# Attention and routed-expert block on one core: first products ahead of the scales, first x block in four transfers, a broadcast copy moved to ScalarE, exponential's table loaded ahead

## The edit

Four things change. (1) The first block's product 0 stands in TensorE's order ahead of the first transpose for the scales, product 1 between the two transposes, and products 2 and 3 behind the second; the groups with the embeddings keep their place behind them. (2) The first x block is loaded by four transfers of 128 tokens, each with a semaphore of its own that its `bn_stats` waits for; on VectorE the split of the first weights moves behind the first two low parts of x, and the last two low parts move ahead of the reductions of the weights. On ScalarE the first two high parts of x move ahead of the first weights. (3) The copy of the maximum over 128 columns moves from VectorE to ScalarE. (4) The half-precision identity is made in `project` instead of at the start of `attend`, where an exponential of one column stands now.

```diff
...
@@ -169,6 +169,7 @@
         rel_lo_done = sem("p_rel_lo_done")
         eps_done = sem("p_eps_done")
         x_loaded = [sem(f"p_x_loaded{i}") for i in range(2)]
+        x_first_loaded = [sem(f"p_x_first_loaded{t}") for t in range(TPB)]
         norm_step = sem("p_norm_step")
         dev_done = sem("p_dev_done")
         turned = sem("p_turned")
@@ -230,7 +231,8 @@
                     sp.dma_start(x_in[p][:, :, :], x_t[bass.ds(tb * B, B), :].rearrange("(t p) c -> p t c", p=P)) \
                       .then_inc(x_loaded[p], 16)
 
-                load_x(0, 0)
+                for t in range(TPB):
+                    sp.dma_start(x_in[0][:, t, :], x_t[t * P:(t + 1) * P, :]).then_inc(x_first_loaded[t], 16)
                 sp.dma_start(ident[:, :], ident_in).then_inc(small_loaded, 16)
                 sp.dma_start(rel_raw[:, :], rel_t).then_inc(small_loaded, 16)
                 for i in range(3):
@@ -370,9 +372,17 @@
                             pe.wait_ge(w_lo_done, 1)
                         elif idx % HEADS == 0:
                             pe.wait_ge(w_lo_rest_done, idx // HEADS)
-                        if idx == 1:
+                        if tb or not 2 <= idx < RING:
+                            product(tb, p, idx)
+                        if tb == 0 and idx == 0:
+                            pe.wait_ge(largest_done, 4)
+                            pe.transpose(rel_ps[:, 0:P], largest[:, :], ident[:, :]).then_inc(gathered, 1)
+                        if tb == 0 and idx == 1:
+                            pe.wait_ge(spread_done, 1)
+                            pe.transpose(rel_ps[:, P:2 * P], spread[:, :], ident[:, :]).then_inc(known, 1)
+                            for i in range(2, RING):
+                                product(tb, p, i)
                             pe.wait_ge(rel_lo_done, 1)
-                        product(tb, p, idx)
                         if tb == SCALED_IN and idx == 8:
                             pe.wait_ge(rel_copied, (tb + 1) * HEADS + 1)
                             pe.wait_ge(w_largest_done, 1)
@@ -390,10 +400,6 @@
                 pe.wait_ge(small_loaded, 32)
                 for t in range(TPB):
                     turn(0, t)
-                pe.wait_ge(largest_done, 4)
-                pe.transpose(rel_ps[:, 0:P], largest[:, :], ident[:, :]).then_inc(gathered, 1)
-                pe.wait_ge(spread_done, 1)
-                pe.transpose(rel_ps[:, P:2 * P], spread[:, :], ident[:, :]).then_inc(known, 1)
                 all_blocks(pe, one)
 
             @block.scalar
@@ -455,11 +461,17 @@
 
                 act.activation(warm[:, :], eps[:, :], ACT.Sqrt)
                 deviation(0)
+                for t in range(2):
+                    norm_high(0, 0, t)
                 high_w(0)
-                for t in range(TPB):
+                for t in range(2, TPB):
                     norm_high(0, 0, t)
                 high_w(1)
                 high_w(2)
+                act.wait_ge(small_loaded, 32)
+                act.activation(ident_half[:, :], ident[:, :], ACT.Copy)
+                act.wait_ge(scale_step, 1)
+                act.activation(spread[:, :], of_all[:, :].to_broadcast([P, P]), ACT.Copy).then_inc(spread_done, 1)
                 act.wait_ge(scales_done, 1)
                 act.activation(rel_hi[:, :], rel_raw[:, :], ACT.Copy, scale=scales[:, REL_SCALE:REL_SCALE + 1]) \
                    .then_inc(rel_hi_done, 1)
@@ -469,8 +481,11 @@
             def _(dve):
                 def statistics(tb, p):
                     n = tb * NORM
-                    dve.wait_ge(x_loaded[p], 16 * (tb // 2 + 1))
+                    if tb:
+                        dve.wait_ge(x_loaded[p], 16 * (tb // 2 + tb % 2))
                     for t in range(TPB):
+                        if not tb:
+                            dve.wait_ge(x_first_loaded[t], 16)
                         dve.bn_stats(stats[:, t, :], x_in[p][:, t, :]).then_inc(norm_step, 1)
                     for t in range(TPB):
                         dve.wait_ge(norm_step, n + TPB + t)
@@ -574,8 +589,6 @@
                 def powers():
                     dve.wait_ge(gathered, 1)
                     dve.tensor_reduce(of_all[:, :], rel_ps[:, 0:P], AX.X, ALU.max).then_inc(scale_step, 1)
-                    dve.wait_ge(scale_step, 1)
-                    dve.tensor_copy(spread[:, :], of_all[:, :].to_broadcast([P, P])).then_inc(spread_done, 1)
                     dve.wait_ge(known, 1)
                     dve.tensor_scalar(power[:, :], rel_ps[:, P:P + 4], MIN_WEIGHT, None, ALU.max).then_inc(scale_step, 1)
                     dve.wait_ge(scale_step, 2)
@@ -610,8 +623,10 @@
 
                 statistics(0, 0)
                 normalise(0, 0)
+                for t in range(2):
+                    norm_low(0, 0, t)
                 low_w0()
-                for t in range(2):
+                for t in range(2, TPB):
                     norm_low(0, 0, t)
                 dve.wait_ge(padded, 1)
                 dve.wait_ge(small_loaded, 32)
@@ -620,9 +635,6 @@
                     if i:
                         dve.wait_ge(w_loaded[i], 16)
                     largest_of(i, w_raw[i][:, :, :].rearrange("p c o -> p (c o)"))
-                    if i == 0:
-                        for t in range(2, TPB):
-                            norm_low(0, 0, t)
                 powers()
                 dve.wait_ge(rel_hi_done, 1)
                 dve.scalar_tensor_tensor(out=rel_lo[:, :], in0=rel_raw[:, :], scalar=scales[:, REL_SCALE:REL_SCALE + 1],
@@ -669,7 +681,6 @@
         r_both = [sb(f"a_r{i}", [P, JPC, 2, P], F16) for i in range(CPT)]
         p_both = [[sb(f"a_p{i}{c}", [P, BY_DMA, 2, QB], F16) for c in range(CPT)] for i in range(2)]
         p_tail = [sb(f"a_p_tail{i}", [P, CPT, 2, QB], F16) for i in range(2)]
-        ident_half = sb("a_ident_half", [P, P], F16)
         tops = sb("a_tops", [P, TPQ, CPT])
         top = sb("a_top", [P, TPQ])
         neg_top = sb("a_neg_top", [P, TPQ])
@@ -677,6 +688,7 @@
         total = sb("a_total", [P, TPQ])
         inv = sb("a_inv", [P, TPQ])
         o_t = sb("a_o_t", [P, QB])
+        warm_exp = sb("a_warm_exp", [P, 1])
         x_own = sb("a_x_own", [P, TPB, DH])
 
         pair_ps = [ctx.enter_context(nc.psum_tensor(f"a_pair{i}", [P, CH], F32)) for i in range(PAIRS)]
@@ -696,7 +708,6 @@
         hi_done = sem("a_hi_done")
         lo_done = sem("a_lo_done")
         turned = [sem(f"a_turned{c}") for c in range(CPT)]
-        ident_ready = sem("a_ident_ready")
         tail_turned = sem("a_tail_turned")
         tail_copied = sem("a_tail_copied")
         weighed = sem("a_weighed")
@@ -926,12 +937,11 @@
                         if late:
                             weigh(*late)
 
-                pe.wait_ge(ident_ready, 1)
                 all_blocks(pe, one)
 
             @block.scalar
             def _(act):
-                act.activation(ident_half[:, :], ident[:, :], ACT.Copy).then_inc(ident_ready, 1)
+                act.activation(warm_exp[:, :], scales[:, 0:1], ACT.Exp, scale=0.0)
 
                 def exponent(n, like, s):
                     t, c = divmod(s, CPT)
@@ -1472,6 +1482,7 @@
         with ExitStack() as pre:
 
             scales = pre.enter_context(nc.sbuf_tensor("scales", [P, SCALES], F32))
+            ident_half = pre.enter_context(nc.sbuf_tensor("identity_half", [P, P], F16))
             k_sb = pre.enter_context(nc.sbuf_tensor("k", [P, 2, T], F16))
             q_sb = [pre.enter_context(nc.sbuf_tensor(f"q{i}", [P, 2, B], F16)) for i in range(RINGS)]
             lw = [pre.enter_context(nc.sbuf_tensor(f"bias_by_column{i}", [P, TPB, SIDE], F32)) for i in range(RINGS)]
@@ -1479,7 +1490,7 @@
             k_loaded = [sem(f"k_loaded{i}") for i in range(CPT)]
             q_loaded = [sem(f"q_loaded{i}") for i in range(RINGS)]
             bias_loaded = [sem(f"bias_loaded{i}") for i in range(RINGS)]
-            ahead = (k_sb, q_sb, lw, lh, k_loaded, q_loaded, bias_loaded)
+            ahead = (ident_half, k_sb, q_sb, lw, lh, k_loaded, q_loaded, bias_loaded)
             project(nc, sem, x_t, w_qkv_t, rel_t, ident_in, ident, scales, q_dram, k_dram, v_dram, rel_dram,
                     w_bins, w_dram, w_scale, *ahead)
             attend(nc, sem, q_dram, k_dram, v_dram, rel_dram, x_t, h1_dram, stats, first, mv, ident, scales,
```

More of the change, by code:

```diff
@@ L98, in project @@
 def project(nc, sem, x_t, w_qkv_t, rel_t, ident_in, ident, scales, q_dram, k_dram, v_dram, rel_dram, w_bins, w_dram, w_scale,
-            k_sb, q_sb, lw, lh, k_loaded, q_loaded, bias_loaded):
+            ident_half, k_sb, q_sb, lw, lh, k_loaded, q_loaded, bias_loaded):
     OUTS = 3 * HEADS
```

## The program it belongs to

```
x: 512 channels x 4096 tokens
n   = layernorm over channels (eps 1e-6)
q,k,v = w_qkv @ n          (4 heads of 128; q scaled by 128**-0.5)
sim = q k^T + relative bias by column (q . rel_width) + by row (q . rel_height)
h   = x + softmax(sim) v
bin = number of thresholds (-1.5 .. 1.5 in 0.5) below the normalised channel 0 of h
out = h + layernorm(h, eps 1e-5) @ W[bin]       (8 matrices of 512 x 512)
```

## Baseline

| what | value |
|---|---|
| median, range of 3 runs | 2032.41 us, 2032.03 to 2035.68 |
| the profiled execution: time, span | 2034.61 us, 2032.8 us |
| TensorE (PE) busy, of the span | 1888.8 us, 93% |
| VectorE (DVE) busy | 1628.7 us, 80% |
| ScalarE (ACT) busy | 1490.7 us, 73% |
| GpSimd (POOL) busy | 1123.7 us, 55% |
| granted TensorE clock, mean | 0.983 |

### One profiled run, no edit

How to read it: one execution, slowest core, us unless ns; L and a number is a source line. 1 busy time by engine, 2 the same in 40 slices (tenths; PEclk the granted TensorE clock), 3 DMA queues, 4 the chain that set the end, 5 groups by cost and what they waited for, 6 DMA issues and landing times. The chain is left out here.

```text
span 2032.8 us, 36801 instructions
## 1 busy us (share of the span) xinstructions
PE 1888.8 (93%) x12710; PEld 1309.2 (64%) x12710; DVE 1628.7 (80%) x2807; ACT 1490.7 (73%) x2112; POOL 1123.7 (55%) x767
## 2 busy tenths in 40 slices
PE   4999999799999999999999899999989999996797
PEld 3777777366666666666666566666656666664454
DVE  5564564699989988999998889999988999996564
ACT  3333554599989887999998889999978999995111
POOL 3110221666666665666666666666656766660464
PEclk9999999899999999999999999999999999998799
DMA  6764796799999999999999999999999999997752
GB/s 210 224 202 141 248 320 208 182 179 193 179 188 188 186 217 206 178 190 185 186 184 211 210 186 189 190 188 186 196 216 183 193 185 188 197 180 139 269 166 89
DMA packets 1094966, 394.10 MB, mean 194 GB/s; under 512 B 980606, under 2 KB 1071230, under 8 KB 1093760
## 3 DMA queue, kind: packets, MB, share of 16 engines
q1 hardware_dynamic: 1080704, 347.65, 86.3%
q0 software_dynamic: 14080, 44.10, 6.7%
HBM read 89.62 MB, written 69.24 MB: 78 GB/s over the span
## 5 line engine op out<-in xcount | busy, mean ns | idle before, releaser
L825 POOL TENSOR_TENSOR a_pos<-bias_by_column,bias_by_row 128x1024 f32<-128x1024 f32 x512 | 973.1, 1901 | 521.4 <-DVE a_tops L996 457.0
L1012 DVE SCALAR_TENSOR_TENSOR a_r<-a_pair,a_r 128x1024 f16<-128x1024 f32 x512 | 624.7, 1220 | 95.3 <-ACT a_r L954 87.5
L996 DVE CUSTOM_DVE_ANT_0 a_rows<-a_pair,a_pos 128x1024 f32<-128x1024 f32 x512 | 625.2, 1221 | 50.8 <-PE a_pair L70 33.3
L944 ACT ACTIVATE a_pair<-a_rows,a_neg_top,scales 128x1024 f32<-128x1024 f32 x512 | 619.4, 1210 | 46.1 <-DVE a_tops L996 45.5
L954 ACT ACTIVATE a_r<-a_pair 128x1024 f16<-128x1024 f32 x512 | 522.7, 1021 | 49.2 <-issue 21.6
L68 PE MATMUL a_o<-a_p,a_v 128*128 128x256 f16 x1792 | 489.9, 273 | 37.1 <-DMA a_p<-a_r 37.1
L70 PE MATMUL a_o<-a_p,a_v 128*128 128x256 f16 x1792 | 490.1, 274 | 0.0
L69 PE MATMUL a_o<-a_p,a_v 128*128 128x256 f16 x1792 | 490.0, 273 | 0.0
L68 PE MATMUL a_pair<-k,q 128*128 128x512 f16 x1024 | 391.2, 382 | 27.4 <-DVE a_r L1012 11.0
L69 PE MATMUL a_pair<-k,q 128*128 128x512 f16 x1024 | 391.0, 382 | 0.0
L70 PE MATMUL a_pair<-k,q 128*128 128x512 f16 x1024 | 390.6, 381 | 0.0
(11 more groups left out here) (172 smaller groups left out, 2376.2 us busy)
## 6 DMA issues: line engine op xcount, KB each, us to landing
p_w_raw<-w_bins POOLq DMA_DIRECT2D x64, 256.0 KB, 4.4
rel_products<-p_rel SPq DMA_DIRECT2D x32, 512.0 KB, 5.0
p_x<-x_t SPq DMA_DIRECT2D x8, 1024.0 KB, 6.9
q_halves<-p_out SPq DMA_DIRECT2D x32, 256.0 KB, 3.5
k_halves<-p_out SPq DMA_DIRECT2D x32, 256.0 KB, 2.7
v_halves<-p_out SPq DMA_DIRECT2D x32, 256.0 KB, 2.2
w_halves<-p_w_out POOLq DMA_DIRECT2D x32, 256.0 KB, 3.8
q<-q_halves SPq DMA_DIRECT2D x32, 256.0 KB, 3.9
```

Source lines behind the costliest of these rows:

```text
L825: pool.tensor_tensor(pos[c][:, :].rearrange("p (x y) -> p x y", y=SIDE), lw[own][:, k, :].unsqueeze(1).to_broadcast([P, CH // SIDE, SIDE]) ...
L944: act.activation(weights_of(like, s)[:, :], rows[s][:, :], ACT.Exp, bias=neg_top[:, t:t + 1], scale=scales[:, TRUE_LOGITS:TRUE_LOGITS + 1] ...
L996: dve.tensor_tensor_reduce(rows[s][:, :], score_of(like, s)[:, :], pos[c][:, :], 1.0, -3.0e38, ALU.add, ALU.max, tops[:, t, c:c + 1]) \
L1012: dve.scalar_tensor_tensor(out=r_both[c][:, :, 1, :], in0=weights_of(like, s)[:, :].rearrange("p (j k) -> p j k", k=P), scalar=2.0 ** P_UP ...
```

## Forecast, written ahead of the run

TensorE was taken to bound the projection once it has begun. A fifth product 5 us earlier plus 1.5 us at the start of the attention made 6.5 us less: 2026.0 us, range 2022.0 to 2030.0.

## Measured

Change in run time: -0.47%.

| | before | after |
|---|---|---|
| median of 6 runs | 2032.48 us | 2024.3 us |
| lowest, highest | 2031.78, 2038.12 | 2019.36, 2025.8 |
| ratio after/before, 95% interval | | 0.9953, 0.994 to 0.9965 |
| span of the profiled execution | 2032.8 us | 2023.1 us |
| mean granted TensorE clock | 0.983 | 0.983 |

The kernel is 8.2 us faster by the medians; the interval of the ratio puts it between 7.1 and 12.2 us.

A forecast was written before the change was run, and what follows sets the result against it.

The forecast's parts named there:

- the main mechanism: Projection: TensorE is busy 98 of 100 us between 100 and 200 us, so time saved before its steady run shifts everything behind.
- the spread's 4.07 us: First block's scales: copying the maximum over 128 columns, 4.07 us on VectorE beside GpSimd's subtractions, should cost about 0.3 us on ScalarE.
- The x block in four transfers: First x block: statistics follow the landings, about 2 us gained; VectorE's new order loses about as much, reductions ending near 25.6 us.
- The sum: Before TensorE's steady run: all gains and losses together start the fifth product near 43.5 us instead of 48.5.
- The waits: Adjacent groups with the embeddings: each waits for ScalarE's copy of the one before, giving back about 1.8 us twice.
- the head's term: Time before TensorE's steady run in the projection: the fifth product starts 5 us earlier.
- The rival: TensorE stays slow through products 1 to 3, falls back in new gaps, 2.3 us per product; about 2031 us; no separate chance.
- The start of the attention: From projection to attention: 1.5 us less, from the 1.28 us table load and about 0.3 us of waiting for the identity.
- The 0.3 us put down for the identity: Start of the attention: the first score no longer waits for the half-precision identity, about 0.3 us.

## Review

### Why the prediction was right, and where its sum was off

**The outcome.** Forecast were 2026.0 us (2022 to 2030), that is 6.5 us less; measured were 2024.3 us, 8.2 us less. The direction and the main mechanism were right: TensorE bounds the projection once it runs, so what is taken off ahead of its steady run stays off. The fifth product of the first block started at 48.46 us before the change and at 40.64 after it, 7.82 us earlier. That lead was 7.23 us at the sixth product and 8.02 us at ScalarE's last reading of a product in the projection.

**The main cause.** The gain is the 7.82 us of the head and 1.47 us at the start of the attention. The head's 7.82 us have two causes of about the same size. One is the order on TensorE: with the old order put back into the changed kernel the fifth product started at 44.60 us, 3.96 us later. Product 0 now runs from 18.30 us in time in which TensorE had stood idle; the groups with the embeddings, now without products between them, give part of that back. The other half is that the second transpose for the scales no longer waits for a copy on VectorE that itself waited for GpSimd. Each start is read from one execution; in the four that give these halves (before, the whole change, the old order put back, the x part alone) TensorE ran its first 12 or 13 matmuls at the slow spacing, so the halves do not come from a difference in TensorE's rate there.

**The step that failed in its reason: the spread's 4.07 us.** The prediction took the copy of the maximum over 128 columns to cost 4.07 us on VectorE "beside GpSimd's subtractions", and the move to ScalarE, for 0.3 us there (it took 0.31), to be what removes that time. On VectorE the copy began at 26.52 us; the timeline of the kernel before shows what it waited for (GpSimd, TensorE and VectorE):

```profile
21.54 8.97 POOL L304 TENSOR_TENSOR p_w_lo<-p_w_raw,p_w_hi 128x2048 fp32r<-128x2048 f32 x2 [20.56 <-ACT p_w_hi L452]
...
25.69 0.47 PE L394 MATMUL p_relps<-identity,p_largest 128*128 128x128 f32 x1 [6.67 <-DVE p_largest L571]
...
30.65 0.47 PE L396 MATMUL p_relps<-identity,p_spread 128*128 128x128 f32 x1 [4.49 <-DVE p_spread L578]
...
194.80 0.23 DVE L529 COPY p_spread<-p_of_all 128x128 f32<-128x128 f32 x1
```

GpSimd ended at 30.51 us and the copy at 30.59 us; the same copy of the same tile took 0.23 us at 194.80 us, where GpSimd was not at work. It was a wait for GpSimd's running instruction. With the x part alone (the first x block in four transfers, and the order on VectorE and ScalarE that goes with it) put into the kernel before, GpSimd began 4 us earlier, the copy still on VectorE took 0.60 us, and the fifth product started at 44.64 us, 3.82 us earlier. With the copy alone on ScalarE it started at 45.23 us, 3.23 us earlier. With all of the change but the copy left on VectorE, the copy took 0.83 us, and the fifth product began as long after GpSimd's start as with the whole change, 23.06 us; the time was 2023.44 us. So two parts of the change remove the same wait, either one is enough, and beside the others the move to ScalarE is worth nothing here. The total did not show the wrong reason, because the whole change has both parts. The Trainium skill, page "SBUF — State Buffer", section "Who interferes with whom", states that VectorE and GpSimd share a port pair as an exclusive lock, held for the whole instruction, and that a copy can enter a mode that needs it. The trace agrees: in three kernels the copy ended 0.07 to 0.08 us behind GpSimd's subtraction, however long it had been waiting. That this copy ran in such a mode is not shown by itself.

**The x block in four transfers.** Predicted were 2 us earlier statistics, lost again to the new order on VectorE, with the reductions still ending near 25.6 us. The statistics ended 2.51 us earlier (9.53 to 7.02 us), the reductions at 25.14 us. The loss was forecast rightly, but the prediction counted the part as worth nothing at the end of VectorE's chain and did not follow it to GpSimd, whose subtractions wait for ScalarE's high halves of the weights and began at 17.58 us instead of 21.54: 2.5 us through the earlier statistics, the other 1.5 us behind them. There lies its worth as long as the copy stays on VectorE. What it adds once the copy is on ScalarE was not run with the new order on TensorE.

**The sizes.** The sum put the fifth product at 43.5 us; it came at 40.64. Product 1 was to end near 30 us, that is 4.4 us behind the reductions, and ended at 28.17. The reductions ended 0.5 us earlier than taken, and product 1 took 2.9 us: TensorE's matmuls, whose starts lay 0.43 us apart in product 0 (512 columns each, so the lower level of its clock, 1.2 GHz, though the granted clock of the profile reads 1.00 there), lay 0.23 us apart in product 1 (the higher, 2.4 GHz). Both together make 1.8 us. The stretch behind it, two products and three groups with two waits for ScalarE's copy of the embeddings, took 12.5 us (28.17 to 40.64) instead of 13.5. The waits, taken as 1.8 us twice, were 1.30 us of idle time twice by the profile's modelled ends of the matmuls, or 1.54 by their starts (2.78 us from group to group, against 1.24 from a group to a product right behind it), so they make 0.5 to 1.0 us of that. Together these are the 2.8 us by which the head's term was too small.

**The rival.** The prediction's other side was a TensorE that stays slow through products 1 to 3 and falls back in the new gaps, at 2.3 us for each product. In the profiled execution of the whole change it did not: behind 1.57 us of idle time ahead of the first transpose and twice 1.30 us between the groups, the matmuls ran 0.23 us apart. But the rival is real. In the profiled execution of the changed kernel with the identity and the table load put back at the start of the attention, product 0 had reached the fast spacing, TensorE then stood idle for 2.20 us, and product 1 began at 0.43 us again, with a granted clock of 0.50 from 26 to 28 us. Product 1 took 4.45 us (25.44 to 29.89) instead of 2.91, and the fifth product came at 42.34 us. Products 2 and 3 were fast there too, so the price was 1.5 us once, and not 2.3 us for each of three products. How often this happens in the executions that were not profiled is not shown.

**The start of the attention.** Predicted 1.5 us, measured 1.47: from ScalarE's last reading of the projection to its first exponential 16.81 us before and 15.34 after. With this part alone undone it was 16.62 us. The table load is 1.28 us of it: without the change it stands directly ahead of the first exponential. That the sum came out to 0.03 us is luck, for this stretch differs by 0.6 to 0.8 us between executions with the same attention part. The 0.3 us put down for the identity were 0.2 us at the first score (4.48 us behind ScalarE's last reading instead of 4.68), and are not shown as a gain at the first exponential.

**What stays open.** The totals cannot check pieces of 2 us: from the first exponential to the end, where all these kernels run the same program, the seven profiled executions took between 1648.9 and 1653.3 us. The pieces are read from the traces; only their sum of about 9 us is borne out by the totals. The new order was not run alone. An estimate from the traces: had the second transpose come at 30.65 us, as before, and the stretch behind it taken the 12.5 us of the changed kernel, the fifth product would have started near 43.1 us, 5.3 us earlier than before. So counted first the order would take more than its half, and the end of the wait for the copy less. How much of the order's 3.96 us is product 0 itself, and how much is that TensorE's rate rises during it and product 1 then runs fast, was not separated.

### What to carry to other kernels

When a small VectorE copy takes many times what the same copy takes elsewhere in the trace, compare its end with the end of GpSimd's instruction: if they coincide, the cure is any change that moves either engine, and two cures do not add up. Work that has all its inputs belongs ahead of a chain of small steps on an engine that would wait for them, but look at what then stands together at the other end: here the groups that share one PSUM tensor gave back 1.30 us twice. Undo one part at a time in the changed kernel as well as adding it alone: the two parts that remove the same wait gave 3.23 and 3.82 us when each was added alone, which counts the wait twice, and undoing one of them gave nothing.

### What the runs showed of the hardware

A 128x128 float32 copy on VectorE took 0.23, 0.60, 0.83 and 4.07 us, according to when GpSimd's subtraction of 128x2048 elements ended. TensorE's first large matmuls started 0.43 us apart and later ones 0.23. The change came 5.3 us after the start of product 0 in the kernel before, 2.7 us after it with only the copy moved to ScalarE, 3.6 us after it in the changed kernel with the identity and the table load put back at the start of the attention, and with the whole change between products 0 and 1. The granted clock of the profile reads 1.00 all through product 0, though its matmuls were 0.43 us apart; where the rate fell back later, in product 1 of the kernel with identity and table load put back, it reads 0.50 at the same spacing. Behind idle times of 1.30 to 1.57 us the rate was still the fast one; behind that one of 2.20 us it was the slow one. Where the table load stood ahead of the first exponential it took 1.28 us, and the exponential began 0.01 to 0.02 us behind it.
